# A graph network kernel: the projection in another TensorE tile, the constants loaded later, column 1 ahead of row 2

**Profile.** One profiled execution on the slowest core, in us unless ns is written; L12 is line 12 of the kernel. 1 busy time (PEld: TensorE's weight loads), 2 busy tenths in 40 slices (PEclk: granted clock), 3 DMA queues, 4 the chain that ended last, 5 costly groups with the idle time before them and its releaser, 6 DMA issues.

```text
span 1420.9 us, 16882 instructions
## 1 busy us (share of the span) xinstructions
PE 1390.1 (98%) x6796; PEld 470.6 (33%) x6796; DVE 545.8 (38%) x984; ACT 229.2 (16%) x767; POOL 0.2 (0%) x4
## 2 busy tenths in 40 slices
PE   5899999999999999999999999999999999999998
PEld 1233333333333333333333333333333333333332
DVE  6212222221313222334578773421523415011888
ACT  1100100100101101111143342201201101020233
POOL 0000000000000000000000000000000000000000
PEclk9999999999999999999999999999999999999999
DMA  9999999999999999999989999999999999988994
GB/s 392 421 421 421 420 421 422 422 420 397 423 376 382 406 367 387 366 375 369 333 342 420 422 420 422 422 421 421 420 421 422 385 419 367 420 303 310 415 421 162
DMA packets 78989, 557.42 MB, mean 392 GB/s; under 512 B 8768, under 2 KB 10944, under 8 KB 11456
## 3 DMA queue, kind: packets, MB, share of 16 engines
q1 hardware_dynamic: 78912, 556.34, 96.9%
HBM read 554.21 MB, written 2.10 MB: 392 GB/s over the span
## 4 chain that ended last, share of the span: by engine, by line
PE 94%; DMA 5%; DVE 0%; SPq 0%; issue 0%; DVEq 0%
PE acc L790 54%; PE acc L795 36%; DMA raw<-in_blocks 5%; PE ps L830 1%; PE ps L824 1%; PE ps L826 1%; PE ps L805 1%; SPq L417 0%; DVE zh L701 0%; SPq L408 0%; PE ps L838 0%; DVE n L684 0%; DVE h_new L712 0%; DVE n L707 0%; DVE part L603 0%
## 5 line engine op out<-in xcount | busy, mean ns | idle before, releaser
L790 PE MATMUL acc<-raw,y 128*64 128x512 f32 x3536 | 768.0, 592 | 2.0 <-DMA raw<-in_blocks 2.0
L795 PE MATMUL acc<-raw,y 128*64 128x512 f32 x2608 | 579.5, 595 | 21.9 <-DMA raw<-in_blocks 21.9
L790 PEld LDWEIGHTS acc<-raw,y 128*64 128x64 f32 x3536 | 253.1, 137 | 500.7 <-issue 496.8
L795 PEld LDWEIGHTS acc<-raw,y 128*64 128x64 f32 x2608 | 182.9, 137 | 391.1 <-issue 352.5
L594 DVE TENSOR_TENSOR part<-acc,part 64x512 f32<-64x512 f32 x191 | 130.9, 685 | 238.8 <-PE acc L795 217.2
L612 DVE TENSOR_TENSOR part<-acc,part 128x512 f32<-128x512 f32 x93 | 64.3, 692 | 169.7 <-PE acc L790 169.7
L603 DVE TENSOR_TENSOR part<-acc,part 64x512 f32<-64x512 f32 x183 | 126.5, 692 | 6.3
L595 DVE COPY part<-acc 64x512 f32<-64x512 f32 x19 | 13.0, 684 | 300.9 <-PE acc L790 296.7
L444 ACT ACTIVATE st<-st 128x4 f32<-128x4 f32 x16 | 3.3, 205 | 595.3 <-DVE st L650 595.3
L471 ACT ACTIVATE r<-ps,bias 128x256 f32<-128x256 f32 x32 | 15.2, 474 | 396.1 <-PE ps L826 396.1
L464 ACT COPY x1w<-sq 32x64 f32<-32x64 f32 x256 | 62.0, 242 | 41.8 <-DVE sq L662 39.0
(11 more groups left out here) (63 smaller groups left out, 277.9 us busy)
## 6 DMA issues: line engine op xcount, KB each, us to landing
raw<-in_blocks SPq DMA_DIRECT2D x526, 1024.0 KB, 13.3
out_x<-x1w SPq DMA_DIRECT2D x16, 128.0 KB, 7.2
x1w<-in_x SPq DMA_DIRECT2D x1, 1024.0 KB, 7.1
x1w<-in_x SPq DMA_DIRECT2D x1, 512.0 KB, 5.1
x1w<-in_x SPq DMA_DIRECT2D x1, 384.0 KB, 3.5
mt<-in_staged SPq DMA_DIRECT2D x1, 262.0 KB, 21.4
consts<-in_consts SPq DMA_DIRECT2D x1, 256.0 KB, 22.9
x1w<-in_x SPq DMA_DIRECT2D x1, 160.0 KB, 2.2
```

Source lines behind the costliest of these rows:

```text
L790: last = nc.tensor.matmul(bank[side, :], (y13, y2)[half][:, u["k"], kt, :], moving, start=opens and kt == 0, stop=closes and kt == KT - 1)
L795: last = nc.tensor.matmul(bank[side, :], (y13, y2)[half][:, u["k"], kt, :], moving, start=opens and kt < 2, stop=closes and kt >= KT - 2)
```

**Timings so far.**

| | before |
|---|---|
| median time of 3 runs | 1424.38 us |
| profiled execution's time / its span | 1422.67 us / 1420.9 us |
| granted TensorE clock | 0.999 |
| TensorE matmul busy | 1390.1 us, 98% |
| VectorE / ScalarE busy | 545.8 us / 229.2 us |
| blocks loaded, rate in the first 300 us | 526 of 1 MB, about 421 GB/s (2.49 us each) |
| L790 doubles / L795 singles, matmul instructions | 3536 / 2608 |
| weight load of the products, 128 x 64 | 137 ns |
| L805 projection, matmul instructions | 128, mean 284 ns |

**Reference program.**

```python
# x (8192, 64), adj (8192, 8192), all float32
h = relu(layernorm(x))
x = x + (adj @ h) @ L0_gnn_weight          # product 1, projection
h = relu(layernorm(x))
h1 = relu(ggc(h, adj, W1, wih1, whh1, bih1, bhh1))     # product 2
x = x + relu(ggc(h1, adj, W2, wih2, whh2, bih2, bhh2)) # product 3

def ggc(x, adj, W, wih, whh, bih, bhh):
    m = adj @ (x @ W)
    gi, gh = m @ wih.T + bih, x @ whh.T + bhh
    r = sigmoid(i_r + h_r); z = sigmoid(i_z + h_z); n = tanh(i_n + r * h_n)
    return (1 - z) * n + z * x
```

**Change tried.** The weight of the projection is laid twice on the diagonal of a 128 x 128 matrix (by the host, in the array that is loaded with x). The sum `agg` holds two halves of 64 features on its partitions; instead of four matmuls with 64 rows, 128 stationary columns and 64 moving columns, there are four with 128 rows, 64 stationary columns and 128 moving columns, two in each half of the array's columns. The output moves from two banks of PSUM to half a bank, in the layout of x, and `norm` reads it there. The constants are issued in front of the 150th block instead of the 60th, and folded behind row 8 instead of row 4. In `todo` the pairs of column 1 stand in front of row 2's uses instead of behind them.

```diff
--- before.py
+++ after.py
@@ -21,7 +21,7 @@
 
 
 BACKS = 4
-WEIGHTS_LOAD, WEIGHTS_ROW = 60, 4
+WEIGHTS_LOAD, WEIGHTS_ROW = 150, 8
 FIRST = ((15, 16), (12, 15), (8, 12), (0, 8))
 
 US = {"double": 3.46, "single": 1.74, "block": 2.49, "landing": 2.2, "project": 0.6, "turn": 0.6, "gates": 1.55,
@@ -214,8 +214,8 @@
         todo = []
         for r in range(NB):
             column = [("D1", i, r - 1) for i in range(r + 1, NB) if r]
-            todo += column * (r == 1) + [("A1", r, k) for k in range(NB - 1, r - 1, -1)] + [("D1", r, r - 1)] * (r > 0)
-            todo += [("B", r, r)] + column * (r > 1)
+            todo += column * (r <= 2) + [("A1", r, k) for k in range(NB - 1, r - 1, -1)] + [("D1", r, r - 1)] * (r > 0)
+            todo += [("B", r, r)] + column * (r > 2)
         for r in range(NB - 1, -1, -1):
             todo += [("D3", r, k) for k in range(NB - 1, r, -1)]
             todo += [("A3", i, r + 1 + (r < 2)) for i in range(r + 1 + (r < 2), NB) if r != 1]
@@ -278,7 +278,7 @@
 
         raw = sb("raw", [P, SLOTS, KT, B])
         part = sb("part", [P, NB, B])
-        x1w = sb("x1w", [P, NB * KT * C + C])
+        x1w = sb("x1w", [P, NB * KT * C + 2 * C])
         x1 = x1w[:, :NB * KT * C].rearrange("p (b k c) -> p b k c", b=NB, k=KT)
 
 
@@ -286,7 +286,9 @@
         y2 = sb("y2", [P, NB, KT, C])
 
         consts = sb("consts", [P, P + 2 * G])
-        w0 = [x1w[:C, NB * KT * C:], x1w[C:, NB * KT * C:]]
+
+
+        w0 = x1w[:, NB * KT * C:]
         ident = consts[:, :P]
         wc = [consts[:, P + i * G:P + (i + 1) * G] for i in range(2)]
         bias = sb("bias", [P, 2, 5])
@@ -315,7 +317,7 @@
         ps_nh = ps[:, 1, :B // 2]
         ps_ni = ps[:, 2, :B // 2]
         ps_y3 = ps[:, 3, B // 2:]
-        ps_x = ps[:, 2:, :P]
+        ps_x = ps[:, 3, :B // 2]
         ps_f = ps[:, 0, :]
         SIDES = (slice(0, C), slice(C, P))
         SQUARES = [slice(i, i + SQUARE) for i in range(0, P, SQUARE)]
@@ -404,7 +406,7 @@
         @block.sync
         def _(sp):
             for b, (lo, hi) in enumerate(FIRST):
-                end = hi * KT * C if b else NB * KT * C + C
+                end = hi * KT * C if b else NB * KT * C + 2 * C
                 sp.dma_start(x1w[:, lo * KT * C:end], x[:, lo * KT * C:end]).then_inc(x_in[b], 16)
             for i, load in enumerate(LOADS):
                 if i == WEIGHTS_LOAD:
@@ -637,8 +639,8 @@
                 if row == 0:
                     dve.wait_ge(table_in, 1)
                 dve.wait_ge(e1_out, row + 1)
-                x_row = x1[:, row, :, :].rearrange("p (c s) f -> p s c f", s=2)
-                step(1, nc.vector.tensor_tensor(x_row, x_row, ps_x.rearrange("p s (c f) -> p s c f", f=C), ALU.add))
+                x_row = x1[:, row, :, :].rearrange("p k f -> p (k f)")
+                step(1, nc.vector.tensor_tensor(x_row, x_row, ps_x, ALU.add))
                 step(2, nc.vector.tensor_reduce(st[:, 0, :], x1[:, row, :, :], AX.X, ALU.add))
                 step(3, nc.vector.tensor_scalar(st[:, 1, :], st[:, 0, :], -1.0 / C, None, ALU.mult))
                 step(4, nc.vector.tensor_tensor(dev[:, :, :], x1[:, row, :, :],
@@ -801,8 +803,8 @@
                 if row == 0:
                     pe.wait_ge(x_in[0], 16)
                 for i in range(KT // 2):
-                    for s, side in enumerate(SIDES):
-                        last = nc.tensor.matmul(ps_x[:, s, i * C:(i + 1) * C], agg[side, i * P:(i + 1) * P], w0[s],
+                    for side in SIDES:
+                        last = nc.tensor.matmul(ps_x[side, i * P:(i + 1) * P], agg[:, i * P:(i + 1) * P][:, side], w0,
                                                 start=True, stop=True)
                 last.then_inc(e1_out, 1)
 
@@ -875,12 +877,14 @@
     staged[:C, 5 * C:8 * C] = np.asarray(L1_gnn_wih2).T
     staged[:, 8 * C:8 * C + 6] = biases(L1_gnn_bih1, L1_gnn_bhh1)
     staged[:, 8 * C + 6:] = biases(L1_gnn_bih2, L1_gnn_bhh2)
+    w0 = np.zeros((P, 2 * C), np.float32)
+    w0[:C, :C] = w0[C:, C:] = np.asarray(L0_gnn_weight)
     blocks = lay(np.asarray(adj).reshape(NB, B, NB, KT, P).transpose(0, 2, 4, 3, 1)).reshape(NB, NB, P, KT * B)
     arrays = {
         "blocks": blocks,
 
         "x": lay(np.concatenate([np.asarray(x).reshape(NB, KT, P, C).transpose(2, 0, 1, 3).reshape(P, -1),
-                                 np.tile(np.asarray(L0_gnn_weight), (2, 1))], axis=1)),
+                                 w0], axis=1)),
         "consts": consts,
         "staged": staged,
     }
```

**Outcome.** Faster: a run takes 0.6% less time than it did.

After the change the kernel takes 1415.63 us (median of five runs, 1414.99 to 1416.62), against 1423.28 us for the kernel before, measured beside it (1422.29 to 1425.08). The ratio is 0.994 [0.993, 0.9951]: 7.65 us less, where 5.8 us were forecast. The time lies 0.13 us above the lower end of the range.

A forecast was written before the change was run, and what follows sets the result against it. TensorE, busy 98% of the span, was taken to bound the kernel. 1424.4 - 2.9 (waits for blocks) - 3.0 (projection) + 0.1 (longer first load) = 1418.6 us, range 1415.5 to 1422.0.

The forecast's parts named there:

- TensorE bounds it, and what leaves its stream leaves the end: Whole kernel: TensorE is busy 98% of the span, so shortening or filling its stream shortens the end; VectorE and ScalarE don't count.
- No wait for a block behind 60 us: Behind row 1: column 1's 13 pairs build some 12 us of lead, rows 2 and 3 use about 18 of some 20.
- What those waits are worth: Stretch behind row 1: three late blocks, by 0.37, 0.58 and 1.97 us; removing these waits gains 2.9 us.
- The constants as a part of the gain: Behind row 1: 0.5 MB issued before load 60 fits two late blocks 3.9 us apart instead of 2.5; moved to load 150.
- The projection: Each row: costs 0.73 us, in the products' tile 0.43 to 0.60; 0.2 us saved in 15 rows, 3.0 us.
- The start: Up to about 60 us, fed block by block: unchanged apart from 32 KB more in the first load, about 0.1 us.

**Why the forecast had the direction and was short in size.**

The change made the kernel 7.65 us faster (1423.28 to 1415.63 us, ratio 0.994 [0.993, 0.9951]); 5.8 us were forecast. The main causes, shown by putting in each part alone, are two: the projection in the products' own tile, which took the time from 1423.77 us (the kernel before, measured beside these runs) to 1419.28 us by itself, and the new order, which took it to 1419.6 us by itself. The moved constants gave 1421.37 us by themselves and have nothing left to give beside the order: with the new order alone no wait for a block is left behind 60 us, and its span of 1417.8 us, less 4.5 us for the projection and 0.15 us for its later start, is the 1413.2 us of the whole change.

**TensorE bounds it, and what leaves its stream leaves the end: held.** The last projection starts 7.5 us earlier than before (715.3 against 722.8 us) and the span is 7.7 us shorter; nothing was given back in the 698 us behind it.

**No wait for a block behind 60 us: held.** The forecast was that 13 pairs of column 1, which use a block in 3.43 us while one takes 2.49 us to come, build enough lead for the singles of rows 2 and 3, which use one in 1.72 us. The doubles' waits are gone, no new ones appear at row 3, and the new order put in by itself does the same with the constants still in front of load 60.

**What those waits are worth: too small.** They were put at 2.9 us, the sum of the idle columns. From the start of one matmul to the start of the next, the stall behind row 1 was 3.6 us, because the idle column begins after the modelled tail of the last matmul, 0.22 us behind the moment when the next could have started, and there were three such waits. The forecast also left out what a wait can do to the clock: in one execution with the old projection done twice, the same 2 us wait was followed by a stretch at a granted clock of 0.53, which cost 1.7 us more. The profiled execution of the kernel before did not pay this, so it is no part of the sum below; it fits that the medians give the order 4.2 us where the stall was 3.6.

**The constants as a part of the gain: true only where they stand alone.** They were read from two blocks 3.9 us apart instead of 2.5, and rightly: moved alone, the distance became 2.58 us. But the stall was then still 2.2 of 3.6 us. It came from singles that use blocks faster than they arrive, and the constants only deepened it.

**The projection: the step that failed, by its size.** The forecast took 0.2 us saved in a row, out of 0.73 us, and let the new one cost 0.43 to 0.60 us, in case the weight load of 137 ns set the pace of four pairs of matmuls (which by itself gives 4 x 0.137 = 0.55 us and not 0.60). It cost 0.44 us, the bottom of that span: with only 64 of the 128 moving columns it fell to 0.23 us, so the streaming columns pace it. The old one cost 0.74 us in nearly every row; the 0.73 was read at row 2, the one row where it was 0.77, and left out the 0.05 us behind the next product. The saving is 0.31 us a row, and nearly all of it is the change of shape, a cost that the forecast didn't name: done a second time in every row, the old projection adds 0.45 us and the new one 0.44 us, so their matmuls cost the same, and the other 0.30 us are leaving the products' tile and coming back. The row that also folds the constants' weights saves only 0.16 us (1.22 to 1.06 us for projection and fold together); the fold has a tile shape of its own (64 x 64), which is still entered and left. Over rows 1 to 15 the traces give 4.5 us (13 x 0.31 + 0.33 + 0.16), against the 3.0 us forecast.

On the change of shape, the Trainium skill ("TensorEngine Tiling (Array Packing)", section Key Properties) says that changing the tiling mode, and not merely the tile, drains TensorE. The trace is in line with this, though it shows no drain as such, since the ends of matmuls are modelled: 0.10 us are lost in front of the projection, and in the kernel before the weight loads stood still for 0.81 us there, so none was made ahead under the last product, while in the changed kernel the first one is made 0.43 us before its matmul, after the usual 0.28 us. Row 1, before and after:

```profile
136.70 0.52 PEld L805 LDWEIGHTS ps<-x1w,agg 64*128 64x128 f32 x8 [0.81 <-issue]
136.51 0.14 PEld L807 LDWEIGHTS ps<-x1w,agg 128*64 128x64 f32 x2 [0.28 <-issue]
```

**The start: about as forecast, within its scatter.** 0.1 us was set down for 32 KB more in the first load. The last block that came late at the start was used at 59.64 us instead of 59.30, but with the old x array it was also 59.51 us (only the constants moved) and 59.79 us (only the order changed); the kernel before had the earliest start of these. So the 0.1 us can't be told from the scatter.

The sum with the measured terms: 3.58 + 4.47 - 0.34 (the later start of that execution) = 7.7 us, against 7.7 us in the spans of the two profiled executions. Nothing of that gain is left to explain.

**What to carry to other kernels.**

When a small matmul interrupts a saturated stream in another tile shape, ask for its entry and exit and not only for its matmuls: doing it twice separates the two in one run. Filling the array with zeros, here half of a doubled weight, cost next to nothing: four pairs took 0.44 us in the new form and 0.45 in the old. Where transfers set the pace in one stretch and compute in the next, put work that uses blocks slowly ahead of work that uses them fast, and measure a stall from start to start, not by the idle column. The gate steps still leave the products' tile, for one of 64 x 64, and pay 0.10 us in front and 0.05 us behind for it; whether they too could be kept in the products' tile was not tried.

**What the runs showed of the hardware.**

- Changing TensorE's tile shape from 128 x 64 to 64 x 128 and back cost 0.30 us together (0.10 in front, 0.15 between the last pair and the next product, 0.05 behind), at a granted clock of 1.00 (2.4 GHz), with no semaphore wait in the trace there. A change to 64 x 64 in the gate steps showed the same 0.10 and 0.05 us; a change of operands and columns within one tile shape cost nothing.
- A wait of 2.0 us for a block was followed by a granted clock of 1.00 in one execution and of 0.53 in another, where the next 32 instructions took 1.7 us longer.
- Weight loads of 137 ns did not slow pairs of matmuls that took 0.06 us with 64 moving columns; with 128 columns a pair took 0.11 us, a quarter of the 0.43 us of the products' pairs with 512.
- The old form with half the moving columns (64) took as long per pair, 0.11 us, as the new one with 128. What holds the old one there was not separated; its weight loads have 128 columns and 187 ns instead of 64 and 137.
